# Row sums of the second layer norm taken on VectorE instead of ScalarE

## The edit

A new function `ln_stats_hy` takes the sum (s1) with a VectorE `reduce_sum`; ScalarE takes the sum of squares, then waits for a semaphore of the reduction and goes on with the same small instructions. Only the layer norm stage above calls it.

```diff
+def ln_stats_hy(P, ch_sum, ch_rst, xi, sq_junk, sl, s1, s2, mean, msq, rstd,
+                width, wait=None):
+    def f_red(v, xi=xi, sl=sl, wait=wait):
+        if wait is not None:
+            v.wait_ge(wait[0].sem, wait[1])
+        v.drain()
+        ch_sum.inc(v.reduce_sum(s1[:, sl], xi, axis=AX))
+    P("vector", f_red)
+    ch_sum.bump()
+
+    def f_stat(sc, xi=xi, sl=sl, wait=wait, sm=ch_sum.n):
+        if wait is not None:
+            sc.wait_ge(wait[0].sem, wait[1])
+        sc.activation(sq_junk, xi, AF.Square, accum_out=s2[:, sl])
+        sc.wait_ge(ch_sum.sem, sm)
         sc.drain()
         sc.mul(mean[:, sl], s1[:, sl], 1.0 / width)
         sc.activation(msq[:, sl], s1[:, sl], AF.Square, scale=1.0 / width)
...
-        ln_stats_sc(P, ch_rst, xi, sqj[:], fjunk2, sl, s1, s2, mean,
+        ln_stats_hy(P, ch_sum, ch_rst, xi, fjunk2, sl, s1, s2, mean,
                     msq, rstd, D, wait=(chx, chx.n))
```

More of the change, by code:

```diff
@@ L89, in f_stat @@
         sc.activation(sq_junk2, xi, AF.Copy, accum_out=s1[:, sl])
+        sc.drain()
+        sc.mul(mean[:, sl], s1[:, sl], 1.0 / width)
+        sc.activation(msq[:, sl], s1[:, sl], AF.Square, scale=1.0 / width)
+        sc.drain()
+        sc.activation(msq[:, sl], msq[:, sl], AF.Copy, scale=-1.0, bias=EPS)
+        sc.drain()
+        sc.activation(rstd[:, sl], s2[:, sl], AF.Ln, scale=1.0 / width,
+                      bias=msq[:, sl])
+        sc.drain()
+        ch_rst.inc(sc.activation(rstd[:, sl], rstd[:, sl], AF.Exp, scale=-0.5))
+    P("scalar", f_stat)
+    ch_rst.bump()
+def ln_stats_hy(P, ch_sum, ch_rst, xi, sq_junk, sl, s1, s2, mean, msq, rstd,
[12 more added lines that the diff above has]
+        sc.wait_ge(ch_sum.sem, sm)
         sc.drain()
```

## What the kernel has to compute

```python
x = x + _layernorm(_L0_attn_ref(_layernorm(x), Wq, Wk, Wv, Wo, bo))     # (8, 4096, 1024)
x = x + _layernorm(_L0_ffn_ref(_layernorm(x), wf, uf, bf, ...))

def _layernorm(x, axis=-1, eps=1e-5):
    m = jnp.mean(x, axis=axis, keepdims=True)
    v = jnp.var(x, axis=axis, keepdims=True)
    return (x - m) / jnp.sqrt(v + eps)
```

## The kernel as it stood

| what | value |
|---|---|
| median time (2 executions) | 3510.65 us (3505.76 to 3515.54) |
| profiled execution, its own time | 3503.42 us |
| its span, slowest core | 3501.9 us |
| VectorE busy in the span | 1014.2 us (29%) |
| ScalarE busy in the span | 554.3 us (16%) |
| stretch 2030 to 2174 us of the trace: ScalarE busy | 98.52 of 144.00 us |
| same stretch: VectorE busy | 46.64 us |
| same stretch: DMA busy share, rate | 0.62, 165 GB/s |

### Profiler output for the unedited kernel

How to read it: one execution, slowest core, us unless ns; L and a number is a source line. 1 busy time by engine, 2 the same in 40 slices (tenths; PEclk the granted TensorE clock), 3 DMA queues, 4 the chain that set the end, 5 groups by cost and what they waited for, 6 DMA issues and landing times.

```text
span 3501.9 us, 31866 instructions; the slowest of 8 cores (3472.7 to 3501.9 us)
## 1 busy us (share of the span) xinstructions
PE 1958.3 (56%) x9540; PEld 924.6 (26%) x9540; DVE 1014.2 (29%) x1754; ACT 554.3 (16%) x1257; POOL 333.6 (10%) x510
## 2 busy tenths in 40 slices
PE   1666455555454555544543012999999996887000
PEld 0323222222232222322221011444444442332000
DVE  0434233343343333433422023211211211222222
ACT  1011121111111111111111055211111111111000
POOL 1010101001101011011021100000000001110111
PEclk9766666666666667666656555999999998999555
DMA  7021211112112111112122866000000003111333
GB/s 118 22 49 24 57 44 47 36 43 48 52 39 58 43 47 45 38 50 55 30 62 62 130 168 165 1 3 11 13 13 13 13 13 63 31 28 42 128 124 114
DMA packets 167406, 186.99 MB, mean 53 GB/s; under 512 B 109886, under 2 KB 122174, under 8 KB 167230
## 3 DMA queue, kind: packets, MB, share of 16 engines
q0 software_dynamic: 53456, 151.38, 17.3%
q1 hardware_dynamic: 113792, 33.57, 4.0%
HBM read 151.68 MB, written 58.72 MB: 60 GB/s over the span
## 4 chain that ended last, share of the span: by engine, by line
PE 51%; DVE 15%; DMA 12%; issue 9%; ACT 7%; another core or an unknown queue 4%; DVEq 1%; POOL 1%; ACTq 0%; POOLq 0%; SPq 0%
PE ps_p L1581 12%; PE ps_a L2025 10%; PE ps_a L2031 10%; DMA xin<-x 6%; PE ps_p L1445 5%; PE ps_p L2118 3%; PE ps_p L2125 3%; DVE otn L1747 3%; PE ps_a L1698 2%; DMA vst<-v_scr 2%; DVE kst L1650 2%; DVE qst L1650 2%; PE ps_rl L1731 2%; ACT pt_sb L1710 2%
## 5 line engine op out<-in xcount | busy, mean ns | idle before, releaser
L1710 ACT ACTIVATE pt_sb<-ps_a 128x512 bf16<-128x512 f32 x128 | 76.1, 595 | 1017.4 <-PE ps_a L1698 1017.4
L1731 PE MATMUL ps_ot<-pt_sb,vst 128*65 128x128 bf16 x256 | 63.0, 279 | 290.9 <-DMA vst<-v_scr 244.6
L2045 ACT ACTIVATE gat<-ps_a,biases 128x512 f32<-128x512 f32 x192 | 131.9, 687 | 584.1 <-PE ps_a L2031 584.1
L2055 DVE TENSOR_TENSOR cT<-cT,gat 128x512 f32<-128x512 f32 x64 | 44.3, 692 | 578.7 <-ACT gat L2045 578.7
L1581 PE MATMUL ps_p<-wq_sb,xlnT_t 128*128 128x512 bf16 x512 | 182.8, 535 | 33.5 <-DVE xlnT_t L1567 33.5
L1445 PE MATMUL ps_p<-wo_sb,zlT_t 128*128 128x512 bf16 x512 | 169.8, 505 | 49.6 <-DVE zlT_t L1431 49.6
L2025 PE MATMUL ps_a<-xtT_sl,wq_sb 128*128 128x512 bf16 x512 | 133.7, 408 | 49.7 <-DMA xtT_sl<-xt_scr 38.4
L2118 PE MATMUL ps_p<-qst,gat 128*128 128x512 bf16 x512 | 122.9, 383 | 65.2 <-DMA gat<-xt_scr 43.9
L1682 POOL DMA_DIRECT2D vst<-v_scr x128 | 96.0, 755 | 535.3 <-DMA v_scr<-vtok 470.2
L2031 PE MATMUL ps_a<-zb,wk_sb 128*128 128x512 bf16 x512 | 125.7, 390 | 0.0
L2125 PE MATMUL ps_p<-kst,zb 128*128 128x512 bf16 x512 | 121.3, 380 | 0.0
(11 more groups left out here) (159 smaller groups left out, 2736.7 us busy)
## 6 DMA issues: line engine op xcount, KB each, us to landing
xin<-x POOLq DMA_DIRECT2D x96, 512.0 KB, 4.7
xin<-xr POOLq DMA_DIRECT2D x32, 512.0 KB, 4.2
x<-x1t POOLq DMA_DIRECT2D x32, 512.0 KB, 3.0
out<-x1t POOLq DMA_DIRECT2D x32, 512.0 KB, 3.0
v_scr<-vtok SPq DMA_DIRECT2D x32, 256.0 KB, 2.0
vst<-v_scr POOLq DMA_DIRECT2D x128, 64.0 KB, 3.3
od<-orow SPq DMA_DIRECT2D x128, 64.0 KB, 1.8
zin<-od POOLq DMA_DIRECT2D x128, 64.0 KB, 3.1
```

The lines of the kernel that those rows point to most:

```text
L1710: ch_exp.inc(sc.activation(pt_sb[:, gbuf * 512:(gbuf + 1) * 512], ps_a[:, abank * 512:(abank + 1) * 512], AF.Exp, scale=0.125))
L1731: inst = t.matmul(psot[0:65, pk4 * 128:(pk4 + 1) * 128], vst[:, vslot * 260 + pk4 * 65: vslot * 260 + (pk4 + 1) * 65], pt_sb[:, gbuf * 512 ...
L2045: ch_gev.inc(sc.activation(gat[:, gi * 512:(gi + 1) * 512], ps_a[:, pg * 512:(pg + 1) * 512], func, bias=biases[:, bcol + mt:bcol + mt + 1]))
```

## Forecast, written ahead of the run

The layer norm stage's loop through VectorE was to become the limit, about 5.85 us a tile: 1.2 us more for each of 31 tiles, 37 us or 1%, giving 3547 us, range 3524 to 3560.

## Measured

The edit cost 1.2% of the run time.

The changed kernel took 3548.09 us (median of 11 runs) beside 3508.5 us for the kernel before (median of 10). The ratio is 1.0124, with a 95% interval of 1.0098 to 1.0149: slower by 1.2%, about 43.5 us by the ratio (1.0124 x 3508.5 - 3508.5; 34 to 52 by its interval). Ratios are worked out from the executions in which no die ran long at a lower clock, medians from all, and the quotient of two printed medians is not the ratio (3548.09/3508.5 is 1.0113). The profiled execution took 3542.31 us, its slowest core's span is 3540.7 us.

What follows compares the result with a forecast made beforehand.

Steps and rivals of the forecast that it cites:

- Sum pass off ScalarE: Layer norm loop through ScalarE and the load: losing the 1.04 us pass alone shortens it to about 4.1 us a tile.
- The sum for the new loop: Layer norm stage, VectorE: eviction path, handovers, reduction and small ScalarE instructions add up to about 5.85 us a tile.
- The first term: Layer norm stage, VectorE: from an apply to the end of its eviction, with the transposes between, 3.03 us.
- the two handovers of 0.1 us: Layer norm stage: handovers before and after the VectorE reduction, estimated at 0.1 us each.
- The load and the Square: Layer norm stage: the next tile's load and Square fit inside the new loop, as a buffer has 11.7 us.
- 37 us for 31 tiles: Layer norm stage: the VectorE loop adds 1.2 us for each tile after the first, 37 us or 1%.
- The slower case: Layer norm reduction: float32 takes twice the bfloat16 time, 1.2 us more a tile, about 3585 us; chance of slower 0.04.
- The faster case: Layer norm stage: reduction hides behind the transposes' wait, the shorter loop gives about 3493 us; chance of faster 0.01.

## Looking back

### Why the prediction was right

The forecast was 3547 us, slower by about 1% because VectorE's program order would close a loop; the kernel took 3548.09 us, 1.0124 times the kernel before (interval 1.0098 to 1.0149). The mechanism held and the terms were close. That the forecast came within about 1 us is luck: ten of the eleven executions spread from 3538 to 3565 us, and two deviations offset each other, a term of the loop that was too long and a kernel that grew by some microseconds more than its layer norm stage (both below).

- *The main cause.* The reduction stands on VectorE behind the previous tile's eviction (VectorE's copy of the transposed tile). ScalarE's small instructions wait for the reduction, the apply (VectorE's normalization of the tile) waits for those, and the transposes, the eviction and the next reduction wait for the apply. That is one serial loop of 5.81 us a tile where the loop through ScalarE and the load took 4.65 us; the layer norm stage grew from 144.2 to 180.2 us on the traced core. With only the reduction of the next tile moved ahead of this tile's eviction, same work and same handover, the kernel took 0.9971 times the kernel before (0.9948 to 0.9995). With the reduction left in its place but its result unread, and both sums on ScalarE, it took 0.9992 times (0.9970 to 1.0014). So the cause is the two together: the reduction's place in VectorE's order and ScalarE's wait for it.
- *Sum pass off ScalarE: 4.1 us a tile if nothing else changed.* Right. With the sum left out altogether the stage took 4.11 us a tile and the kernel 0.9950 times the kernel before (0.9929 to 0.9970). The gain of about 17 us was real and was overpaid by the new loop.
- *The sum for the new loop, 3.03 + 0.1 + 1.2 + 0.1 + 1.44 = about 5.85 us.* The trace of the changed kernel has 2.88 from apply to the end of the eviction (2061.10 to 2063.98), 0.09 to the reduction, 1.22 for it, 0.14 to the first small instruction, and 1.44 from that to the next apply: 5.77 us in that tile, 5.81 on the mean. The first term was 0.15 too long, because the tile of the old trace that it was read from was a long one: the next three there take 2.87 to 2.88 us, and with 2.88 the same sum gives 5.72 us a tile and a forecast of about 3544 us. The other terms were right to 0.04 us, also the two handovers of 0.1 us, for which the forecast named no row.
- *The load and the Square (ScalarE's sum of squares) of the next tile fit inside.* Right. In the changed kernel the Square of a tile ends 3.6 us before the first small instruction, and after the first tile no Square waits for a load.
- *37 us for 31 tiles.* The stage grew by 36.0 us on the traced core. The two traced spans differ by 38.8 us, the medians by 39.6, and the ratio says 43.5 us with an interval of 34 to 52; what lies beyond the stage's 36.0 us was not followed.
- *The slower case, a float32 reduction at twice the time.* It did not happen: 1220 ns on float32, the same as the 1.22 us of the bfloat16 one. The Trainium skill, page "VectorE: DVE Perf Modes", section "The perf-mode tier table (the rule you actually need)", lists `tensor_reduce` at 1x for both types, and the two durations agree. Its price, 37 us more, was about right: with the reduction done twice in a row the stage took 214.3 us, 34.1 us more than with one.
- *The faster case, a reduction hidden behind the transposes' wait, about 3493 us.* In the changed kernel it could not happen, because the eviction is ahead of it in the order. The Trainium skill, page "PSUM — Partial Sum Buffer", section "Engine vs sequencer instructions", says that VectorE's queue is strictly first in, first out. The trace agrees: VectorE idles 1.37 us ahead of the eviction while the next tile lies in its buffer, its Square already done (2061.80 us, the eviction starts at 2063.29), and the reduction starts only when the eviction has ended. With the reduction put there by the program, the loss was gone, and the kernel took 3501.42 us. The 3493 us are what the kernel took with no sum at all (3493.06 us); the moved reduction and its handover still make the path from a load's landing to the apply 0.2 us longer (2.94 us against 2.74).
- *Was it VectorE's load, or contention for the tile?* No: the kernel with the unread reduction does the same VectorE work at the same place, reads the same tile, and takes 0.9992 times the kernel before.

### What to carry to other kernels

Before moving work to an idle engine, write down what stands before and behind it in that engine's order: an engine that is a third busy can still be a serial loop if its wait for another engine and that engine's wait for it meet in one tile. Price the change as two loops, the one that gets shorter and the one that the new dependence closes, and take the longer. When the second wins, look for a place in the order where the engine already waits, and issue the next tile's work there.

### What the runs showed that was not expected

In these kernels the stage was even over the cores where VectorE's order set its pace, and uneven where the loads did. Over the eight cores of the profiled execution it took 180.1 to 180.3 us with one reduction and 214.3 to 214.6 us with two, but 141.5 to 145.2 us before, 128.9 to 137.7 us with the reduction moved ahead of the eviction, and 125.0 to 127.5 us with no sum. With the reduction unread and both sums on ScalarE it lies between, 140.0 to 141.2 us; there VectorE's own work takes nearly as long as the round through the load. Why the loads differ between cores was not tried.

The prize was small even without the price: with the reduction in the better place the kernel takes 0.9971 times the kernel before, where leaving the sum out altogether gives 0.9950. The intervals of these two ratios overlap (0.9948 to 0.9995 and 0.9929 to 0.9970), but the stage lengths above do not.
